# Side-unit order in a causal attention kernel: the transposes of x at the end of a tile, and two steps of room behind each unit

### Which function is being tuned?

```python
xn = layernorm(x, g_in)
q = (xn @ Wq).reshape(b, n, H, DH).transpose(0, 2, 1, 3) * scale
k, v = split(xn @ Wkv)                   # one head of 64, with the null key and value ahead
sim = einsum('bhid,bjd->bhij', q, k) + bias
sim = where(causal or mask, neg, sim)
out = einsum('bhij,bjd->bhid', softmax(sim), v)
out = layernorm(out.reshape(b, n, 1024) @ Wo, g_out)
return x + out
```

### What was edited?

The units of x move from the head of the side order to its end, and are those of tile t + 2 in place of t + 1, so that those of tiles 0 and 1 both stand ahead of the first step. The order of k, att, v and out changes too. The room of each unit in tiles 4 and later, `at - 1` before, is `at - 2`. The end of the stretch over which units are laid moves by a row. Load, moments and norm of x come earlier in the tile (head 3 for 7, rows 8, 10 and 16 for 16, 18 and 24).

```diff
--- before.py
+++ after.py
@@ -301,25 +301,27 @@
         assert piece == len(pieces)
 
 
-        BESIDE = [("x", 0), ("x", 1)] + [("q", i) for i in range(8)] + [
-            ("att", 0), ("k", 0), ("att", 1), ("v", 0), ("out", 0), ("att", 2), ("out", 1), ("att", 3), ("out", 2),
-            ("out", 3)]
+        BESIDE = [("q", i) for i in range(8)] + [
+            ("k", 0), ("att", 0), ("v", 0), ("att", 1), ("att", 2), ("att", 3), ("out", 0), ("out", 1), ("out", 2),
+            ("out", 3), ("x", 0), ("x", 1)]
         COST = {"x": 4, "q": 12, "k": 12, "v": 24, "att": 4, "out": 24}
-        PROLOGUE = [u for u in BESIDE if u[0] in "xqkv"]
-        EPILOGUE = [u for u in BESIDE if u not in PROLOGUE]
+        PROLOGUE = BESIDE[-2:] + [u for u in BESIDE if u[0] in "qkv"]
+        EPILOGUE = [u for u in BESIDE if u[0] in ("att", "out")]
         UQ = H // 2
         assert (B, H, CO, D) == (2, 16, 8, 512)
 
         number = {(0, *u): n for n, u in enumerate(PROLOGUE)}
+        number |= {(1, "x", b): len(PROLOGUE) + b for b in range(B)}
         apart = set()
         unit_of, beside = {}, {step: [] for step in range(BEGIN, len(steps))}
-        units, sides = len(PROLOGUE), 0
+        units, sides = len(PROLOGUE) + B, 0
         for t in range(QT):
-            theirs = ([(t + 1, *e) for e in PROLOGUE] if t + 1 < QT else []) + (
+            theirs = ([(t + 1, *e) for e in PROLOGUE if e[0] != "x"] if t + 1 < QT else []) + (
+                [(t + 2, *e) for e in PROLOGUE if e[0] == "x"] if t + 2 < QT else []) + (
                 [(t - 1, *e) for e in EPILOGUE] if t > 0 else [])
             theirs.sort(key=lambda e: BESIDE.index(e[1:]))
             start_at = first_step[STEPS * t + (0 if t + 1 < QT else 10)]
-            end_at = first_step[STEPS * t + STEPS - 2]
+            end_at = first_step[STEPS * t + STEPS - (3 if t < APART_FROM else 1)]
             total, before = sum(COST[e[1]] for e in theirs), 0
             for e in theirs:
                 cost = COST[e[1]]
@@ -331,7 +333,7 @@
                 apart.add(e)
                 number[e] = sides
                 sides += 1
-                room = max(1, start_at + before * (end_at - start_at) // total - at - 1)
+                room = max(1, start_at + before * (end_at - start_at) // total - at - 2)
                 for k in range(room):
                     if k * cost // room < (k + 1) * cost // room:
                         beside[at + k].append((e, k * cost // room, (k + 1) * cost // room))
@@ -436,14 +438,14 @@
                         turn_row(waiting[1])
                         waiting = next(rows, None)
                     load_bias(t, h // 4, h % 4)
+                    if h == 3 and t < QT - 2:
+                        load_x(t + 2)
                     if h == 7:
                         if t > 1:
                             eng.wait_ge(y_ready, B * (t - 1))
                             store(t - 2)
                         if t > 0:
                             load_residual(t - 1)
-                        if t + 2 < QT:
-                            load_x(t + 2)
             while waiting:
                 turn_row(waiting[1])
                 waiting = next(rows, None)
@@ -587,8 +589,8 @@
                 nc.gpsimd.tensor_tensor(tmp[:, c, :].rearrange("p (h d) -> p h d", d=DH),
                                         wq32[:, c, :].rearrange("p (h d) -> p h d", d=DH),
                                         nk.unsqueeze(1).broadcast_to([P, H, DH]), ALU.mult).then_inc(product_ready, 1)
+            x_std(1)
             over_partitions(2, 14, 16)
-            x_std(1)
 
             heads_done = 0
             for t in range(QT):
@@ -609,7 +611,7 @@
                         over_partitions(3, 16, 24)
                     if t > 1 and r == 3:
                         rows_out(t - 2)
-                    if r == 18 and t + 2 < QT:
+                    if r == 10 and t < QT - 2:
                         x_std(t + 2)
                 if t > 0:
                     y_std(t - 1)
@@ -762,6 +764,8 @@
             eng.wait_ge(ident_ready, 1)
             for kind, i in PROLOGUE:
                 other(0, kind, i, 0, COST[kind])
+            for b in range(B):
+                other(1, "x", b, 0, COST["x"])
             for step in range(BEGIN, len(steps)):
                 if step + AHEAD in pe_group:
                     turn_p(step + AHEAD)
@@ -883,6 +887,8 @@
                 if (kind, i) == ("q", 0):
                     weights_high()
                 other(0, kind, i)
+            for b in range(B):
+                other(1, "x", b)
             next_row, quads = 0, 0
             for step in range(-AHEAD, len(steps)):
                 if step == -AHEAD:
@@ -1178,9 +1186,9 @@
                 if at == 0:
                     if r == 0 and t > 1:
                         norm_y(t - 2)
-                    if r == 16 and t + 2 < QT:
+                    if r == 8 and t < QT - 2:
                         moments_x(t + 2)
-                    if r == 24 and t + 2 < QT:
+                    if r == 16 and t < QT - 2:
                         norm_x(t + 2)
                     if r % BODY == 4 and row > BODY:
                         inverses(row // BODY)
```

### Where does the old version spend its time?

One profiled execution on the slowest core, in us unless ns is written; L12 is line 12 of the kernel. 1 busy time (PEld: TensorE's weight loads), 2 busy tenths in 40 slices (PEclk: granted clock), 3 DMA queues, 4 the chain that ended last, 5 costly groups with the idle time before them and its releaser, 6 DMA issues.

```text
span 2012.2 us, 60418 instructions
## 1 busy us (share of the span) xinstructions
PE 1767.5 (88%) x22976; PEld 1389.3 (69%) x22976; DVE 1660.1 (83%) x4353; ACT 1408.9 (70%) x3085; POOL 890.3 (44%) x1264
## 2 busy tenths in 40 slices
PE   0679998889999988988998998899999999999995
PEld 0567786777777766666776776666766777776774
DVE  6788887888888977778888887888888888889893
ACT  1477786667777767677776776677777777777771
POOL 4044433222322226665665555454554444445443
PEclk9899999999999999999999999999999999999997
DMA  3123232222323227868778676666557556667741
GB/s 119 35 70 97 74 112 77 76 90 79 97 88 106 85 64 164 148 145 187 152 167 170 151 163 149 158 150 148 142 139 184 140 131 172 143 150 173 161 112 42
DMA packets 324736, 251.97 MB, mean 125 GB/s; under 512 B 276193, under 2 KB 282849, under 8 KB 321378
## 3 DMA queue, kind: packets, MB, share of 16 engines
q1 hardware_dynamic: 322448, 239.39, 48.2%
q10 hardware_dynamic: 2002, 8.73, 2.2%
HBM read 164.18 MB, written 8.39 MB: 86 GB/s over the span
## 4 chain that ended last, share of the span: by engine, by line
PE 57%; DVE 18%; issue 8%; ACT 8%; DMA 3%; POOL 0%; DVEq 0%; SPq 0%; POOLq 0%; ACTq 0%
PE tp L637 15%; PE tp L725 13%; PE sp L713 8%; PE sp L715 8%; DVE ps L1141 7%; PE op L749 4%; PE op L753 4%; PE op L751 4%; DVE ptl L928 4%; ACT ps L839 3%; DMA pt<-hl 2%; ACT pth L793 2%; DVE qa L928 2%; DVE atl L928 1%; ACT qa L793 1%
## 5 line engine op out<-in xcount | busy, mean ns | idle before, releaser
L793 ACT ACTIVATE pth<-tp 128x512 f16<-128x512 f32 (+3 forms) x1024 | 524.9, 515 | 354.7 <-PE tp L725 347.8
L928 DVE SCALAR_TENSOR_TENSOR ptl<-tp,pth 128x512 f16<-128x512 f32 (+3 forms) x1024 | 598.7, 585 | 5.5 <-ACT pth L793 5.2
L1141 DVE CUSTOM_DVE_ANT_0 ps<-sp,bs,rowmin 128x512 f32<-128x512 f32 (+3 forms) x768 | 495.7, 645 | 111.2 <-PE sp L715 85.4
L725 PE MATMUL tp<-ident,ps 128*128 128x128 f32 x3328 | 552.7, 280 | 23.1 <-DVE ptl L928 16.5
L713 PE MATMUL sp<-k,qa 128*128 128x512 f16 (+3 forms) x1280 | 451.3, 353 | 40.9 <-DVE rowmin L1141 33.6
L715 PE MATMUL sp<-k,qb 65*128 65x512 f16 (+3 forms) x1280 | 452.6, 354 | 0.0
L839 ACT ACTIVATE ps<-ps,lifted 128x1152 f32<-128x1152 f32 (+7 forms) x256 | 417.4, 1631 | 8.3
L749 PEld LDWEIGHTS op<-v,pth 128*128 128x128 f16 x3328 | 311.3, 99 | 153.7 <-DVE ptl L928 70.2
L725 PEld LDWEIGHTS tp<-ident,ps 128*128 128x128 f32 x3328 | 384.7, 143 | 44.2 <-DVE ptl L928 29.7
L749 PE MATMUL op<-v,pth 128*128 128x64 f16 x3328 | 405.2, 194 | 1.4 <-DVE ptl L928 1.3
L1141 DVE CUSTOM_DVE_ANT_0 ps<-sp,bs,nsn 128x512 f32<-128x512 f32 (+3 forms) x512 | 355.4, 694 | 61.9 <-issue 30.5
(11 more groups left out here) (129 smaller groups left out, 3172.7 us busy)
## 6 DMA issues: line engine op xcount, KB each, us to landing
bs<-in_fside_16xSxS SPq DMA_DIRECT2D x16, 1024.0 KB, 6.1
bs<-in_fside_16xSxS SPq DMA_DIRECT2D x16, 960.0 KB, 5.2
bs<-in_fside_16xSxS SPq DMA_DIRECT2D x16, 896.0 KB, 4.8
bs<-in_fside_16xSxS SPq DMA_DIRECT2D x16, 832.0 KB, 5.1
bs<-in_fside_16xSxS SPq DMA_DIRECT2D x16, 768.0 KB, 4.6
bs<-in_fside_16xSxS SPq DMA_DIRECT2D x16, 704.0 KB, 4.8
bs<-in_fside_16xSxS SPq DMA_DIRECT2D x16, 640.0 KB, 4.5
bs<-in_fside_16xSxS SPq DMA_DIRECT2D x16, 576.0 KB, 4.7
```

The costliest lines, as they stand in the source:

```text
L725: ins = nc.tensor.transpose(tp[:, unit_slot(n), i * P:(i + 1) * P], ps[:, row % ROWS, kb * P:(kb + 1) * P], ident[:, :])
L793: return nc.scalar.activation(dst, src, ACT.Copy, scale=scale)
L928: return nc.vector.scalar_tensor_tensor(out=dst, in0=src, scalar=scale, in1=hi_half, op0=ALU.mult, op1=ALU.subtract)
L1141: nc.vector.tensor_tensor_reduce(ps[:, row % ROWS, a:e], sp[:, q % SP, 0:e - a], bias_row(t, h, a, e), -1.0, least, ALU.add, ALU.min, rowm ...
```

### What were the times without the change?

| | us |
|---|---|
| time, median of 3 runs | 2010.2 (2007.47 to 2012.87) |
| the profiled execution's own time | 2013.89 |
| its span | 2012.2 |
| PE busy | 1767.5 (88%) |
| DVE busy | 1660.1 (83%) |
| ACT busy | 1408.9 (70%) |
| POOL busy | 890.3 (44%) |

### Did it help?

Faster: a run takes 2.2% less time than it did.

| | before | after |
|---|---|---|
| time, median of 4 runs, us | 2010.45 (2007.47 to 2012.87) | 1966.49 (1963.92 to 1971.22) |
| ratio, 95% interval | | 0.9778 (0.9758 to 0.9797) |
| span of the profiled execution, us | 2012.2 | 1969.5 |
| PE busy, and span less PE busy, us | 1767.5, 244.7 | 1749.6, 219.9 |
| mean granted TensorE clock | 0.973 | 0.984 |

What follows compares the result with a forecast made beforehand. TensorE was taken to bound the kernel, VectorE close behind. Some 30 us of waits saved, less 6 and about 3, left 21, of which VectorE lets through 12: 2010 - 12 = 1998; predicted 1999 us, range 1980 to 2020.

Steps and rivals of the forecast that it cites:

- the 12 us that the forecast added up to: Whole kernel: of the 21 us left after give-backs, VectorE lets through a bit over half, 12 us.
- TensorE bounds the stage, VectorE lets through a bit over half of what it saves.: Where the change acts: TensorE busy 154.80 of 170 us, VectorE 143.94; of 21 us saved, 12 remain.
- Waits for the eviction of x: the 12.6 us of the queries go, 10 of the 24.6 of the transposes.: Shared PSUM slot, tiles 4 to 15: query products lose all 12.6 us of waits, x transposes about 10 of 24.6.
- a wait is worth at most its length.: Where TensorE bounds the kernel: removing a TensorE wait gains at most its length; VectorE soon takes part back.
- About 8 of the 22.3 us behind query products, by the wider gap.: Query products waiting behind other query products, 22.3 us in 30 waits: the wider gap saves about 8.
- strongest way to the other side: Tiles 4 to 7: one-step query units starve VectorE, attention transposes wait 2 us: 19 + 20 more, 2028 us; slower 0.27.
- Attention transposes in a row, each waiting for the unit ahead (41.8 us), give back 6.: Three attention transposes in a row each wait about 1 us for the unit ahead: 6 us given back.
- The transposes of the second tile cost about 3 us at the start.: Kernel start, where nothing overlaps: second tile's transposes and two evictions of 0.60 and 0.69 us cost about 3 us.

### Why was the prediction wrong: the clock left out, the room and the attention transposes misjudged?

The forecast was 1999 us, faster, with a range of 1980 to 2020; the time is 1966.49. The main cause of the gain of 44 us is the new order of the side units, x at the end of the tile above all, together with the stretch over which they are laid. With the old room it takes 74.9 us off (1938.05 against 2012.98). Step by step: the new stretch alone 15.9 us, x moved on top of it 47, and the attention transposes put together, ahead of the output products, 12.4. The second part of the change, one step less of room, gives 28 to 31 us of it back (28.4 between the two times; 31 by the two distances from the kernel before, 74.9 and 44.0).

Against the 12 us that the forecast added up to stand 24.8 us less outside matmuls and 17.9 us less inside them, 42.7 in all between the profiled executions.

- **"TensorE bounds the stage, VectorE lets through a bit over half of what it saves."** The first half holds: after the change TensorE is busy 631.1 of the 664.1 us of tiles 12 to 15. The second failed. VectorE's busy time is the same in all kernels (1657.6 to 1662.5 us), and with the new order and the old room PE's waits for VectorE in the scores and in the turning of p stayed at 30.3 and 14.6 us (33.6 and 16.5 before): nothing was taken back there. What came back in the full change (72.4 and 35.5 us) is the room's doing.
- **"Waits for the eviction of x: the 12.6 us of the queries go, 10 of the 24.6 of the transposes."** The mechanism was right and the size too small: 3.1 us are left of the 24.6, and none of the 12.6, though 2.5 us now fall on the turning of p. Of the 12.6 us, 8.6 lay in tiles 0 to 3, which have no slot of their own for side units. Moving x is worth more than these 37 us: on top of the new stretch, 47 us.
- **The step that failed outright: "a wait is worth at most its length."** TensorE's clock was left out. In the kernel before it is granted at half, 1.2 GHz, for 107 us of the span, after the change for 63, with x moved and the old room for 52. In tile 8 of the kernel before, PE's timeline has the wait of the second x unit, and the stretches around it (columns: us, PE busy, PEld, DVE, ACT, POOL, PEclk, DMA share, GB/s) have the clock:

```profile
747.66 0.64 PE L656 MATMUL tp<-ident,xin 128*128 128x128 f32 x4
...
751.28 0.98 PE L656 MATMUL tp<-ident,xin 128*128 128x128 f32 x4 [2.35 <-DVE xtl L928]
...
753.76 0.37 PE L637 MATMUL tp<-xth,wqh 128*128 128x256 f16 x1 [0.65 <-DVE xtl L928]
753.93 0.42 PE L637 MATMUL tp<-xtl,wqh 128*128 128x256 f16 x1
```

```profile
741.00:751.50 10.50, 7.00 (x108) 5.39 (x107) 8.95 (x23) 8.77 (x21) 6.67 (x9) 1.00 0.45 112
751.50:754.90 3.40, 2.75 (x24) 2.43 (x23) 2.15 (x7) 0.60 (x1) 2.14 (x4) 0.50 1.04 227
```

  PE was busy for 7.00 of 10.50 us and waited 2.35 at one go; then the clock fell, and four transposes took 0.98 us for 0.64, a product 0.42 for 0.27. So a long wait can be paid twice. It is not so each time: of the 16 waits of 2 us and more from tile 4 on in the kernel before, 12 had a stretch at half clock begin during them or within 3 us after, and 4 had not (one of 2.50 us at 924.5 among them). After the change 3 such waits are left. Over the whole kernel the same 22976 matmuls took 17.9 us less after the change, 42 per cent of the difference of the spans. An estimate from the two traces puts nearly all of that down to the clock: set against the mean of the same matmuls at full clock, those begun in half-clock stretches took 40.4 us more before and 23.5 after, a difference of 16.9. The Trainium skill, in "TensorE: Matmul & The Clock Gate", section "A second HAM failure mode: psum-queue depth-cycling", tells of a kernel whose clock swings between half and full because TensorE idles briefly between groups of matmuls as it cycles through PSUM. This trace agrees in that a wait for a PSUM slot came ahead of the fall from 1.00 to 0.50 in the two stretches above; here it was a single wait of 2.35 us.
- **"About 8 of the 22.3 us behind query products, by the wider gap."** The waits fell by 17.8 us, but the gap is no gain. With the room alone changed the kernel took 2026.92 us against 2012.98. All 12 products of a query unit then go in one step in tiles 4 to 7; VectorE stands without work, then has the queries to evict before the p that PE needs, and the waits of p there rise from 15.6 to 40.9 us. The prediction had this as its strongest way to the other side, at 19 us for tiles 4 to 7, from 0.6 us more of starving VectorE for each of 32 query units; the room alone cost 21.7 us there (457.5 against 435.8), 18.7 with the new order (439.6 against 420.9), and VectorE's idle time ahead of the evictions of queries rose by 17.7 us. So it was sized well and left out of the sum. One premise of it was wrong: 12 products of 273 ns were taken to last 3.3 us, but they overlap, start 0.11 us apart and are done in 1.47. And it saw only tiles 4 to 7: with the new order the room cost 15.3 us more in tiles 8 to 15, where waits for scores rose from 14.9 to 57.8 us. That part was not followed to its cause.
- **"Attention transposes in a row, each waiting for the unit ahead (41.8 us), give back 6."** The row was misread. Its 41.8 us are not waits of the attention transposes but of the products that come next in the slot, those of the output above all, as the kernel before has them (L637 is the line of the products, ath the attention output; the last figure is what they waited for that eviction):

```profile
L637 PE MATMUL tp<-woh,ath 128*128 128x256 f16 x512 | 143.8, 281 | 32.7 <-DVE atl L928 31.3
```

  Before, all four attention units had a product next in the slot, two of them a product of the output; in the new order two have a product next and two another transpose. So the term had the wrong sign: all waits for the eviction of attention transposes fell from 43.2 us to 23.7, and with the old room the kernel is 12.4 us faster with the whole new order than with x moved alone. Between those two kernels these waits fell from 33.1 to 25.0 us; the rest of the 12.4 was not taken apart. Nor did the transposes in a row wait 2 us each, as the other side had it: after the change it was 15.7 us in 16 waits.
- **"The transposes of the second tile cost about 3 us at the start."** Nothing of it is seen: the first exponential starts at 73.3 us after, at 74.4 before.
- **Not in the prediction: the stretch.** It stood in the change and was left at nothing. Laying the units over a row more in tiles 4 to 15 and a row less in tiles 0 to 3, with nothing else changed, took 15.9 us off: 26.5 in tiles 8 to 11, against 11.0 lost in tiles 0 to 3. Positions are whole steps, so one row shifts nearly every unit.

What stays open: why x is worth more at the end than at the head. Left at the head with free steps behind it, and the new stretch from tile 4 on, the kernel took 1978.80 us; moved, with the new stretch, 1950.46. In tiles 4 to 15 the free steps gave 11.1 us, the move 36.1. In tiles 8 to 11 the kernel with free steps took 530.8 us against 507.6; whether that is the place of x or the steps on which the other units then fall was not told apart. The earlier load and norm of x came with the move and were not tried by themselves.

### What carries over to other kernels?

Short units that hand one buffer to the next need their steps elsewhere than next to one another: price their waits by the row of waits, look up which instruction it is that waits, and add what the clock loses behind long ones, by comparing PE's busy time for equal numbers of matmuls. Be wary of freeing steps by packing matmuls more tightly: here, where VectorE feeds on the main stream, the burst made it idle and then late. Where one change moves order, stretch and packing, time them apart; here order and stretch took 74.9 us off, and the packing put 28 to 31 back.

### What did the runs show of the hardware?

- A wait of 2.35 us of TensorE was followed by 3.4 us at half clock, in a stage where PE is busy 89 per cent (491.67 of 550.00 us); with x moved and the old room, where the longest wait of this stage was 1.73 us, tiles 8 to 11 had a granted clock of 1.00 throughout, and 13.2 us less of PE busy for 6611 matmuls.
- Not every such wait was followed by half clock: of 16 of 2 us and more from tile 4 on, 4 were not.
- From the start of the four transposes of one x unit to that of the next, over one PSUM slot that ScalarE and VectorE both read, 3.62 us passed (747.66 to 751.28), of which the transposes took 0.64.
- A wait for a transposing DMA can stand ahead of the same: in tile 8 PE waited 2.94 us for one, and the clock fell to 0.50 for the 3.4 us from 795.8 on:

```profile
794.72 0.20 PE L749 MATMUL op<-v,pt 128*128 128x64 f16 x1 [2.94 <-DMA pt<-hl]
```

```profile
787.50:795.80 8.30, 5.17 (x71) 4.10 (x72) 6.01 (x18) 4.55 (x10) 4.25 (x8) 1.00 1.16 270
795.80:799.20 3.40, 3.40 (x25) 2.10 (x24) 0.76 (x2) 1.32 (x4) 1.16 (x2) 0.50 1.06 266
```
